# A selective state-space layer on one core: B as diagonal matrices in the matmul that turns dt*u, one resident identity for the sum, chunk-outer order

## The chip, the cores and the metric

The kernel runs on one core of one Trainium2 chip, as one program with five engines: TensorE (PE; its weight loads are PEld), VectorE (DVE), ScalarE (ACT), GpSimd (POOL) and SyncE (SP), which issues the transfers. The metric is the device time of one execution, in microseconds. All arithmetic is f32.

## The reference

Four batches of x, each 512 steps of time T by D=256. The condition gives shift, scale and gate; then comes a layer normalisation, a Mamba block with DI=512 channels and N=16 states, and the gated residual.

```python
ada = einsum('bc,ec->be', silu(c), ada_w) + ada_b
shift, scale, gate = split(ada, 3, axis=1)
xn = _layernorm(x, ln_g, ln_b) * (1.0 + scale[:, None, :]) + shift[:, None, :]
xz = einsum('bsd,ed->bse', xn, in_proj_w)
x_in, z = split(xz, 2, axis=-1)
u = silu(causal_conv(x_in, conv_w, 4 taps) + conv_b)
x_dbl = einsum('bsd,ed->bse', u, x_proj_w)          # 64 + 16 + 16 columns
dt_r, B, C = split(x_dbl, [64, 64 + 16], axis=-1)
dt = softplus(einsum('bsr,dr->bsd', dt_r, dt_proj_w) + dt_proj_b)
A = -exp(A_log)
def step(h, inp):                                    # over the 512 steps
    dt_t, B_t, C_t, u_t = inp
    dA = exp(dt_t[:, :, None] * A)
    h = h * dA + (dt_t * u_t)[:, :, None] * B_t[:, None, :]
    return h, einsum('bdn,bn->bd', h, C_t)
y = (ys + u * D_param) * silu(z)
out = x + gate[:, None, :] * einsum('bsd,ed->bse', y, out_proj_w)
```

## The kernel before

The 512 channels are C=4 chunks of 128, one channel to a partition, with time along the row. A **unit** is one batch b, one state n and one chunk c: 256 units. Each unit takes a chain over the engines:

- ACT makes d_a = exp(dt * A) (line 687), 128x512.
- dt*u is kept turned (dtu_rows, time on the partitions), where B is a number per partition. ACT (line 378) or DVE (line 380) multiplies four pieces of 128 steps by it into v_buf, and PE turns the result back with four transposes against the identity into dbu_ps (line 570). The table DVE_V says which pieces DVE takes.
- DVE scans: h = d_a * h + dbu (line 805), the first operand in SBUF and the second in PSUM.
- POOL multiplies h by C, spread over the partitions (c_rep, loaded from DRAM): line 460.
- PE adds the product into y_ps by four accumulating transposes (line 589). The product is the stationary operand and the identity the moving one, so y comes out with time on the partitions. y starts as the turned u*D (DVE line 777, PE line 582).

Units run with n outside and c inside, so that all four chunks have their sum open at once: four y_ps banks, two dbu_ps banks and two work_ps banks fill PSUM. After a batch DVE gates (line 815), PE turns back (line 537), ACT copies (line 671), and PE multiplies by w_out (line 542).

The rest of a batch, its prologue, is spread between the units of the batch before it: statistics and normalised x on DVE (lines 736, 750), in-projection (PE line 505), the four-tap convolution (first tap ACT line 638, three taps DVE line 761), silu (ACT line 605), z (PE line 510, ACT line 643), x_dbl (PE line 516), dt (PE line 520; softplus as Abs, Exp, Ln on ACT, lines 656, 619, 621, and a DVE maximum-add, line 769), dt*u (POOL line 470) and its turning (PE line 533, ACT line 667).

Everything is written by hand as a list: put(pos, engine, ...) gives each step a position counted in units, the list is sorted, and each engine works through its own steps in that order. Nothing overtakes; a step that waits holds all that stands behind it on its engine. Rings bound how far engines run apart: RA=6 d_a, RH=5 h, RP=8 products. A silu needs another function table than exp, so preload_act_table_set stands around the silu stage (line 611).

Of the kernel before, what the change touches and what calls it, by code (L numbers as in the profile page):

```python
# [5 lines left out]
def mamba_block(nc, x_rows, x_cols, c_cols, vectors, ada_w, in_x_w, in_z_w, x_proj_w, dt_proj_w, out_w, out_cols):  # L6

# [16 lines left out]
    R = dt_proj_w.shape[0] - 1  # L24
# [5 lines left out]
    U = N * C  # L30


    at = {}
    col = 0
    for name, width in (("ln_g", DC), ("ln_b", DC), ("ada_b", EA), ("conv_w", C * TAPS), ("conv_b", C),
                        ("d_param", C), ("a_log", C * N)):
# [11 lines left out]
    S = BATCHES * N  # L48

    ctx = ExitStack()  # L50
    with ctx:
# [10 lines left out]
        w_dt = sb("w_dt", [R + 1, DI])  # L62
        w_out = sb("w_out", [P, C, D])
        ident = sb("ident", [P, P])
        v_buf = sb("v_buf", [P, RV, KT, DI])

        w_ada = v_buf[:].rearrange("p a k d -> p (a k d)")[:, 0:CC * EA * P].rearrange("p (c e) -> p c e", c=CC)
# [15 lines left out]
        xh = sb("xh", [P, KT, D])  # L83
        xn = sb("xn", [P, 2, DC, T])
        u = sb("u", [P, C, T])
        dt_rank = sb("dt_rank", [R + 1, T])
        bc = sb("bc", [P, T])
        soft = sb("soft", [P, SOFT, T])
        dt = sb("dt", [P, 2, C, T])
        dtu = sb("dtu", [P, C, T])  # L90
        dtu_rows = sb("dtu_rows", [P, 2, KT, DI])
        bc_rows = sb("bc_rows", [P, 2, KT, 2 * N])
        z_rows = sb("z_rows", [P, KT, DI])
        c_rep = sb("c_rep", [P, RC, T])
        d_a = sb("d_a", [P, RA, T])
        h = sb("h", [P, RH, T])
        prod = sb("prod", [P, RP, T])
        yg = sb("yg", [P, KT, DI])
        yg_cols = sb("yg_cols", [P, C, T])
        o_sb = sb("o_sb", [P, DC, T])  # L100
# [3 lines left out]
        y_ps = [ctx.enter_context(nc.psum_tensor(f"y_ps{k}", [P, DI], F32)) for k in range(KT)]  # L104
        dbu_ps = [ctx.enter_context(nc.psum_tensor(f"dbu_ps{i}", [P, T], F32)) for i in range(2)]
        work_ps = [ctx.enter_context(nc.psum_tensor(f"work_ps{i}", [P, T], F32)) for i in range(2)] + y_ps + dbu_ps

# [9 lines left out]
        loaded_x = [sem(f"loaded_x{i}") for i in range(2)]  # L117
        loaded_xt = sem("loaded_xt")
        c_stored = sem("c_stored")
        c_loaded = [sem(f"c_loaded{i}") for i in range(RC)]  # L120
        out_stored = sem("out_stored")

        pick_ready = sem("pick_ready")
        ident_zero = sem("ident_zero")
        ident_ready = sem("ident_ready")
        cond_ready = sem("cond_ready")
        ada_mm = sem("ada_mm")
        mod_step = sem("mod_step")
# [5 lines left out]
        KINDS = {"xt": DC, "in": C, "z": KT, "xp": 1, "dt": C, "bct": 1, "b_rep": 1, "du": KT, "yt": C, "o": DC}  # L134
        STEPS = {"in": DC, "z": DC, "xp": C, "o": C}
        made = {k: sem(f"{k}_made") for k in KINDS}
        taken = {k: sem(f"{k}_taken") for k in KINDS}
        dt_ready = taken["dt"]
        rank_ready = sem("rank_ready")
# [723 lines left out]
```

## Time and profile before

| | us |
|---|---|
| median of 3 runs | 472.9 (472.44 to 475.47) |
| the profiled execution, first to last instruction (the only time recorded of it) | 470.3 |
| DVE busy | 415.9 |
| PE busy / ACT busy / POOL busy | 413.9 / 375.1 / 353.4 |
| first scan starts | 44.65 |
| last of the 256 scans ends | 458.3 |

The busy share of an engine is an average over a start of some 45 us in which nothing is scanned, a long middle part, and an end of 12 us. In the middle part an operation's own duration overlaps the next one's start, so the time that it takes from its engine is read from the starts of neighbours rather than from its mean duration.

### The profile page before, as it was taken

The page shows a single profiled execution, that of the slowest core. Times are in us where ns is not written, and L with a number is a line of the kernel's source. Part 1 is how long each engine was busy: PE and PEld are TensorE (multiplying, and loading weights), DVE is VectorE, ACT ScalarE, POOL GpSimd, SP SyncE. Part 2 cuts the span into 40 slices and gives each one's busy share as a digit, 9 for nine tenths or more (in the row PEclk, how much of TensorE's full clock was granted, in tenths as well). Part 3 has the DMA queues.
Part 4 walks back from the last instruction along what each step waited for, and adds up shares of the span by engine and source line. Part 5 has one row for each costly group of instructions (what it writes and reads, how often), then busy time and mean ns, then how long its engine had stood idle before and what let it go on. Part 6 is the DMA issues. An engine that isn't in the chain of part 4 may idle for free.

```text
span 470.3 us, 7640 instructions
## 1 busy us (share of the span) xinstructions
PE 413.9 (88%) x2600; PEld 309.5 (66%) x2600; DVE 415.9 (88%) x493; ACT 375.1 (80%) x583; POOL 353.4 (75%) x280
## 2 busy tenths in 40 slices
PE   7999598998785988998899898998899899989797
PEld 7536476576674866676676675676776796766573
DVE  3677989799999899699999999699999998997992
ACT  1466888899895799799996699799998799796941
POOL 1000576699998767699998777589999899897990
PEclk9795899999998899999999999999999999999999
DMA  8504011031111101011021311110112411310001
GB/s 265 169 24 160 17 30 45 24 94 45 47 45 45 44 26 45 24 47 47 27 64 53 105 46 37 33 47 27 42 47 79 118 49 48 135 46 23 1 0 46
DMA packets 16260, 27.22 MB, mean 58 GB/s; under 512 B 1757, under 2 KB 5469, under 8 KB 16222
## 3 DMA queue, kind: packets, MB, share of 16 engines
q1 hardware_dynamic: 16222, 26.74, 17.9%
q8 instruction: 21, 0.34, 0.3%
q14 instruction: 17, 0.14, 0.1%
HBM read 24.51 MB, written 2.23 MB: 57 GB/s over the span
## 4 chain that ended last, share of the span: by engine, by line
PE 35%; DVE 30%; ACT 19%; issue 10%; POOL 3%; DMA 1%; DVEq 0%; SPq 0%; ACTq 0%; POOLq 0%
DVE h L805 20%; PE dbu_ps L570 9%; ACT d_a L687 8%; PE y_ps L589 8%; ACT v_buf L378 5%; PE work_ps L510 5%; PE work_ps L542 4%; DVE u L761 3%; POOL prod L460 3%; DVE v_buf L380 2%; ACT soft L619 2%; PE work_ps L516 2%; ACT soft L656 1%; DMA v_buf<-in_ada_w 1%; DVE yg L815 1%
## 5 line engine op out<-in xcount | busy, mean ns | idle before, releaser
L460 POOL TENSOR_TENSOR prod<-h,c_rep 128x512 f32<-128x512 f32 x256 | 332.6, 1325 | 92.6 <-DVE h L805 69.5
L805 DVE TENSOR_TENSOR_SCAN h<-d_a,dbu_ps 128x512 f32<-128x512 f32 x252 | 294.2, 1203 | 24.6 <-PE dbu_ps L570 22.9
L570 PE MATMUL dbu_ps<-ident,v_buf 128*128 128x128 f32 x1008 | 159.8, 282 | 42.2 <-DVE h L805 35.8
L687 ACT ACTIVATE d_a<-dt,a_neg 128x512 f32<-128x512 f32 x256 | 179.4, 716 | 4.9 <-DVE h L805 4.7
L570 PEld LDWEIGHTS dbu_ps<-ident,v_buf 128*128 128x128 f32 x1008 | 112.9, 142 | 71.7 <-DVE h L805 50.4
L589 PE MATMUL y_ps<-ident,prod 128*128 128x128 f32 x1024 | 155.0, 275 | 0.0
L589 PEld LDWEIGHTS y_ps<-ident,prod 128*128 128x128 f32 x1024 | 123.9, 142 | 43.2 <-issue 38.5
L378 ACT ACTIVATE v_buf<-dtu_rows,bc_rows 128x512 f32<-128x512 f32 x188 | 134.0, 713 | 1.7 <-DVE h L805 0.8
L380 DVE TENSOR_SCALAR v_buf<-dtu_rows,bc_rows 128x512 f32<-128x512 f32 x64 | 34.5, 543 | 0.0
L510 PE MATMUL work_ps<-w_z,xn 128*128 128x512 f32 x64 | 31.1, 598 | 1.3 <-DVE u L761 1.3
L542 PE MATMUL work_ps<-yg_cols,w_out 128*128 128x512 f32 x64 | 31.6, 593 | 0.0
L761 DVE SCALAR_TENSOR_TENSOR u<-work_ps,vec,u 128x511 f32<-128x511 f32 (+2 forms) x36 | 26.6, 740 | 0.8
L505 PE MATMUL work_ps<-xn,w_x 128*128 128x512 f32 x48 | 24.6, 594 | 0.0
L631 ACT ACTIVATE xn<-work_ps,ln_shift,ln_scale 128x512 f32<-128x512 f32 x8 | 6.2, 777 | 21.3 <-PE work_ps L500 21.2
L638 ACT ACTIVATE u<-work_ps,vec 128x512 f32<-128x512 f32 x12 | 9.4, 780 | 11.7 <-PE work_ps L505 7.5
L643 ACT ACTIVATE z_rows<-work_ps 128x512 f32<-128x512 f32 x16 | 9.4, 598 | 10.8 <-PE work_ps L510 10.7
L510 PEld LDWEIGHTS work_ps<-w_z,xn 128*128 128x128 f32 x64 | 10.7, 190 | 8.8 <-issue 6.0
L470 POOL TENSOR_TENSOR dtu<-dt,u 128x512 f32<-128x512 f32 x12 | 16.2, 1349 | 0.0
L464 POOL TENSOR_TENSOR rstd<-var_eps,minus_half 128x4 f32<-128x4 f32 x4 | 4.4, 1094 | 12.8 <-DVE var_eps L743 12.6
L520 PE MATMUL work_ps<-dt_rank,w_dt 65*128 65x512 f32 x24 | 12.6, 606 | 1.0 <-DVE dt L769 1.0
L815 DVE TENSOR_TENSOR yg<-y_ps,z_rows 128x512 f32<-128x512 f32 x16 | 10.7, 669 | 2.4 <-PE y_ps L589 2.3
L667 ACT COPY dtu_rows<-work_ps 128x512 f32<-128x512 f32 x12 | 7.0, 585 | 6.9 <-PE work_ps L533 6.4
(81 smaller groups left out, 298.9 us busy)
## 6 DMA issues: line engine op xcount, KB each, us to landing
c_rep<-c_dram SPq DMA_DIRECT2D x64, 256.0 KB, 3.2
x_sb<-in_x_rows SPq DMA_DIRECT2D x4, 512.0 KB, 4.0
xt_sb<-in_x_cols SPq DMA_DIRECT2D x4, 512.0 KB, 3.8
out_cols<-o_sb SPq DMA_DIRECT2D x8, 256.0 KB, 2.1
v_buf<-in_ada_w SPq DMA_DIRECT2D x3, 512.0 KB, 7.1
w_x<-in_in_x_w SPq DMA_DIRECT2D x1, 512.0 KB, 7.3
w_z<-in_in_z_w SPq DMA_DIRECT2D x1, 512.0 KB, 8.7
w_out<-in_out_w SPq DMA_DIRECT2D x1, 512.0 KB, 9.6
```

The source lines that it names most:

```text
L378: op = nc.scalar.activation(dst, src, ACT.Copy, scale=scale)
L380: op = nc.vector.tensor_scalar(dst, src, scale, None, ALU.mult)
L460: nc.gpsimd.tensor_tensor(prod[:, i % RP, :], h[:, i % RH, :], c_rep[:, s % RC, :], ALU.mult).then_inc(prod_ready, 1)
L470: nc.gpsimd.tensor_tensor(dtu[:, c, :], dt[:, b % 2, c, :], u[:, c, :], ALU.mult).then_inc(dtu_ready, 1)
L505: last = nc.tensor.matmul(ps[:], lhsT=w_x[:, step, j * P:(j + 1) * P], rhs=xn[:, b % 2, step, :], start=first, stop=final)
L510: last = nc.tensor.matmul(ps[:], lhsT=xn[:, b % 2, step, j * P:(j + 1) * P], rhs=w_z[:, step, :], start=first, stop=final)
L542: last = nc.tensor.matmul(ps[:], lhsT=w_out[:, step, j * P:(j + 1) * P], rhs=yg_cols[:, step, :], start=first, stop=final)
L570: last = nc.tensor.transpose(dbu_ps[i % 2][:, k * P:(k + 1) * P], v_buf[:, v_slot(b * N + n), k, c * P:(c + 1) * P], ident[:])
L589: last = nc.tensor.matmul(y_ps[c][:, k * P:(k + 1) * P], lhsT=prod[:, i % RP, k * P:(k + 1) * P], rhs=ident[:], is_transpose=True, start=F ...
L687: nc.scalar.activation(d_a[:, i % RA, :], dt[:, b % 2, c, :], ACT.Exp, scale=a_neg[:, c * N + n:c * N + n + 1]).then_inc(da_ready, 1)
L761: nc.vector.scalar_tensor_tensor(u[:, j, delay:T], ps[:, 0:T - delay], vec[:, w:w + 1], u[:, j, delay:T], ALU.mult, ALU.add).then_inc(take ...
L805: nc.vector.tensor_tensor_scan(h[:, i % RH, :], d_a[:, i % RA, :], dbu, 0.0, ALU.mult, ALU.add).then_inc(scan_done, 1)
```

## The change

1. **B as diagonal matrices.** v_buf and its 252 multiplications on ACT and DVE go. Per batch and pair of states j (J=8 pairs) a tile diag holds, for each of four pieces of time, a 128x256 matrix whose columns are the identity times B of state 2j and of state 2j+1, interleaved. PE then multiplies dtu_rows (stationary) by diag (moving, 256 columns) four times, and gets dbu of both states, interleaved in two PSUM banks. The scan reads it with a step of two elements. diag is made once per batch and pair: by ACT (eight activations of 128 columns each), DVE or POOL (two operations of 512 columns each).
2. **Pairs.** The product is one POOL operation of 1,024 elements for two units (a **group**, 128 of them). The last one is DVE's.
3. **One identity for the sum.** The identity is the stationary operand and the product moves, in two matmuls of 512 columns; y keeps channels on the partitions, so turning y back and its copies go. u*D becomes one matmul with a diagonal of D.
4. **Chunk-outer order.** Order is batch, chunk, pair, state. Two y_ps banks suffice, four banks hold dbu_ps; C of a whole batch stays in c_rep (8 loads of 512 KB a batch in place of 16 of 256 KB).
5. **Softplus** is one activation from its own function table, and dt's bias an operand of it. DVE's maximum-add goes, and so does DVE's u*D.
6. **Convolution.** In batch 0 chunks 1 and 3 are convolved on PE with diagonals that POOL makes; all other chunks take three DVE taps as before.
7. Rings: RA=6 d_a, RH=3 and RP=3 groups. x_sb, xn and xt_sb are single now, and dt*u of batches 1 to 3 is written where x was.

The core of the diff:

```diff
-    LAG = 6
-    RA, RH, RP = 6, 5, 8
-    RV, RC = 3, 6
-
-    DVE_V = (0, 0, 0, 0, 0, 0, 0, 4, 0, 4, 0, 0, 4, 0, 3, 0)
-    SOFT = 4
+    RA, RH, RP = 6, 3, 3
+    RD = J + 2
+    RU, RT, RW = 6, 6, 6
+    SUM_LAG = 4.3
     WARM_UP = 22
+    PE_CONV = ((1, 3), (), (), ())
+    DIAG_0 = ("dve", "dve", "pool", "pool", "pool", "dve", "act", "act")
+    DIAG_N = ("act", "act", "act", "dve", "act", "act", "dve", "act")
...
+            silu = front + 32
+            put(silu, "act", "silu_table")
+            for half in range(2):
+                put(silu + 0.1 + 0.1 * half, "act", "silu_u", half, b)
+            for c in range(C):
+                put_stage(silu + (-1.3, -0.4, 2.4, 3.3)[c], "z", c, b, 0.3)
+                put(silu + 0.4 + 0.1 * c, "act", "z", c, b)
+            put(silu + 0.9, "act", "exp_table")
...
+            soft = silu + 11
+            put(soft, "act", "softplus_table")
+            for c in range(C):
+                put_stage(soft + (-2.2, -1.4, 1.2, 2)[c], "dt", c, b)
+                put(soft + 0.1 + 0.1 * c, "act", "dt", c, b)
+                put(soft + 3 + 1.5 * c, "pool", "dtu", c, b)
+                put_stage(soft + 6 + 1.5 * c, "du", c, b)
...
+                for j in range(J):
+                    g = group_no(b, c, j)
+                    put(2 * g - 1.95 if g > 1 else -3 + 0.1 * g, "pe", "dbu", b, c, j)
+                    put(2 * g + 2 + SUM_LAG, "pe", "sum", b, c, j)
+                    put(2 * g + 2, "pool" if g < G - 1 else "dve", "prod", b, c, j)
+                    for n in range(2):
+                        i = 2 * g + n
+                        put(i, "dve", "scan", b, c, j, n)
+                        put(i - RA + 1 if i >= RA else -70 + i, "act", "exp", b, c, j, n)
+                put((q + 1) * PASS + SUM_LAG + 1.4, "dve", "gate", b, c)
...
+            if engine == "act":
+                for k in range(KT):
+                    for n in range(2):
+                        op = nc.scalar.activation(diag[:, slot, k, :, n], ident[:], ACT.Copy, scale=bc_rows[:, j, k, n:n + 1])
+            else:
+                eng = nc.vector if engine == "dve" else nc.gpsimd
+                for n in range(2):
+                    op = eng.tensor_tensor(diag[:, slot, :, :, n], ident[:].unsqueeze(1).broadcast_to([P, KT, P]),
+                                           bc_rows[:, j, :, n].unsqueeze(2).broadcast_to([P, KT, P]), ALU.mult)
...
+                    nc.gpsimd.tensor_tensor(prod[:, g % RP].rearrange("p n t -> p (n t)"),
+                                            h[:, g % RH].rearrange("p n t -> p (n t)"), c_rep[:, j, :],
+                                            ALU.mult).then_inc(prod_ready, 1)
...
+                    for k in range(KT):
+                        op = nc.tensor.matmul(dbu_ps[g % 2][:, k * 2 * P:(k + 1) * 2 * P], lhsT=rows[:, k, :],
+                                              rhs=diag[:, (b * J + j) % RD, k].rearrange("p t n -> p (t n)"), start=True, stop=True)
...
+                    for n in range(2):
+                        op = nc.tensor.matmul(y_ps[(b * C + c) % 2][:], lhsT=ident[:], rhs=prod[:, g % RP, n, :], start=False,
+                                              stop=(j == J - 1 and n == 1), skip_group_check=True)
...
+                    nc.scalar.activation(dt[:, q % RT, :], ps, ACT.Softplus,
+                                         bias=vec[:, at["dt_b"] + j:at["dt_b"] + j + 1]).then_inc(taken["dt"], 1)
...
+                    dbu = dbu_ps[g % 2][:].rearrange("p (t n) -> p n t", n=2)[:, n, :]
+                    nc.vector.tensor_tensor_scan(h[:, g % RH, n, :], d_a[:, i % RA, :], dbu, 0.0, ALU.mult,
+                                                 ALU.add).then_inc(scan_done, 1)
```

How the order moves at the places that matter. **ScalarE, the silu stage of batch 1**, inside batch 0. Before (d_a is the exp of a unit, u the silu, z_rows the silu of z):

```order
L378 ACTIVATE v_buf<-dtu_rows,bc_rows 128x512
L611 ACT_TABLE_LOAD
L605 ACTIVATE u<-u 128x2048
L643 ACTIVATE z_rows<-work_ps 128x512 x2
L611 ACT_TABLE_LOAD
L687 ACTIVATE d_a<-dt,a_neg 128x512 x5
L378 ACTIVATE v_buf<-dtu_rows,bc_rows 128x512
```

And now, with sz in the place of z_rows:

```order
L758 ACTIVATE d_a<-dt,a_neg 128x512 x4
L653 ACT_TABLE_LOAD
L758 ACT_TABLE_LOAD
L758 ACTIVATE d_a<-dt,a_neg 128x512
L688 ACT_TABLE_LOAD
L688 ACTIVATE u<-u 128x1024 x2
L722 ACTIVATE sz<-work_ps 128x512 x4
L659 ACT_TABLE_LOAD
L758 ACTIVATE d_a<-dt,a_neg 128x512 x7
```

The table change and the exp of unit 37 have the same position, so that exp falls behind the load of the silu table: the exp table is loaded again for it, and the silu table once more after it. Four loads stand where two did. **ScalarE, the softplus stage**, 11 units on, has the same form, where before it needed no table:

```order
L656 ACT_TABLE_LOAD
L758 ACT_TABLE_LOAD
L758 ACTIVATE d_a<-dt,a_neg 128x512
L731 ACT_TABLE_LOAD
L731 ACTIVATE dt<-work_ps,vec 128x512 x4
L659 ACT_TABLE_LOAD
```

The one exp between the loads is unit 48's. **GpSimd, where dt*u of batch 1 is multiplied.** Before (dtu is the output):

```order
L460 TENSOR_TENSOR prod<-h,c_rep 128x512 x34
L470 TENSOR_TENSOR dtu<-dt,u 128x512
L460 TENSOR_TENSOR prod<-h,c_rep 128x512
L470 TENSOR_TENSOR dtu<-dt,u 128x512
L460 TENSOR_TENSOR prod<-h,c_rep 128x512 x5
L470 TENSOR_TENSOR dtu<-dt,u 128x512
L460 TENSOR_TENSOR prod<-h,c_rep 128x512 x2
L470 TENSOR_TENSOR dtu<-dt,u 128x512
```

And now (x_sb is where dt*u goes):

```order
L474 TENSOR_TENSOR prod<-h,c_rep 128x1024 x19
L403 TENSOR_TENSOR x_sb<-dt,u 128x512
L474 TENSOR_TENSOR prod<-h,c_rep 128x1024
L403 TENSOR_TENSOR x_sb<-dt,u 128x512
L474 TENSOR_TENSOR prod<-h,c_rep 128x1024
L403 TENSOR_TENSOR x_sb<-dt,u 128x512
L474 TENSOR_TENSOR prod<-h,c_rep 128x1024
L403 TENSOR_TENSOR x_sb<-dt,u 128x512
```

The four multiplications stood with one, five and two products between them; now a single product, of twice the size, stands between each two of them.

## Rows read from the trace of the kernel before

**Rows 1.** The page: busy time of each engine, its share and instructions.

```profile
PE 413.9 (88%) x2600; PEld 309.5 (66%) x2600; DVE 415.9 (88%) x493; ACT 375.1 (80%) x583; POOL 353.4 (75%) x280
```

**Rows 2.** Busy time of each engine by stretch, then clock, DMA share, GB/s.

```profile
0.00:72.80 72.80, 61.77 (x267) 42.72 (x268) 51.70 (x87) 43.54 (x70) 21.09 (x24) 0.84 0.34 111
...
72.80:458.30 385.50, 343.50 (x2305) 262.40 (x2304) 361.49 (x404) 329.83 (x511) 331.07 (x255) 0.99 0.15 48
...
458.30:470.30 12.00, 8.66 (x33) 4.39 (x31) 2.74 (x4) 1.76 (x3) 1.27 (x1) 1.00 0.12 45
```

**Rows 3.** The same view, for the scans alone, over the middle stretch.

```profile
72.80:458.30 385.50, 282.59 (x242) 0.99 0.15 48
```

**Rows 4.** Waits of VectorE, 72.8 to 458.3: total us, times, longest.

```profile
DVE h L805 <- PE dbu_ps L570: 21.2, 24, 2.2
```

**Rows 5.** Timeline, VectorE at the start: start us, us from first to last, count.

```profile
24.44 4.54 DVE L761 SCALAR_TENSOR_TENSOR u<-y_ps,vec,u 128x511 f32<-128x511 f32 x6 [0.22 <-ACT u L638]
...
31.40 0.68 DVE L724 COPY dt_rank<-dbu_ps 64x512 f32<-64x512 f32 x1 [2.41 <-PE dbu_ps L516]
...
44.65 1.22 DVE L805 TENSOR_TENSOR_SCAN h<-d_a,v_buf 128x512 f32<-128x512 f32 x1
```

**Rows 6.** Groups of operations, shapes apart: busy us, mean ns, idle before.

```profile
L460 POOL TENSOR_TENSOR prod<-h,c_rep 128x512 f32<-128x512 f32 x256 | 332.6, 1325 | 92.6 <-DVE h L805 69.5
...
L380 DVE TENSOR_SCALAR v_buf<-dtu_rows,bc_rows 128x512 f32<-128x512 f32 x64 | 34.5, 543 | 0.0
...
L777 DVE TENSOR_SCALAR u<-u,vec 128x512 f32<-128x512 f32 x12 | 9.7, 806 | 0.0
...
L769 DVE SCALAR_TENSOR_TENSOR dt<-work_ps,soft 128x512 f32<-128x512 f32 x12 | 7.8, 672 | 0.0
...
L773 DVE TENSOR_TENSOR dtu<-dt,u 128x512 f32<-128x512 f32 x4 | 2.8, 692 | 0.1
```

**Rows 7.** Timeline of VectorE in the middle stretch.

```profile
143.11 1.34 DVE L777 TENSOR_SCALAR u<-u,vec 128x512 f32<-128x512 f32 x1
...
149.62 2.43 DVE L750 TENSOR_SCALAR xh<-x_sb,mean_var,rstd 128x256 f32<-128x256 f32 x4
...
165.86 2.29 DVE L761 SCALAR_TENSOR_TENSOR u<-work_ps,vec,u 128x511 f32<-128x511 f32 x3
...
168.06 4.54 DVE L805 TENSOR_TENSOR_SCAN h<-d_a,dbu_ps 128x512 f32<-128x512 f32 x4
```

**Rows 8.** Timeline of GpSimd in the middle stretch.

```profile
169.35 4.98 POOL L460 TENSOR_TENSOR prod<-h,c_rep 128x512 f32<-128x512 f32 x4 [2.06 <-DVE h L805]
...
230.40 14.91 POOL L460 TENSOR_TENSOR prod<-h,c_rep 128x512 f32<-128x512 f32 x11
```

**Rows 9.** Timeline of ScalarE through a silu stage.

```profile
187.46 1.28 ACT L611 ACT_TABLE_LOAD   x1
...
190.49 1.91 ACT L605 ACTIVATE u<-u 128x2048 f32<-128x2048 f32 x1
...
195.18 0.60 ACT L643 ACTIVATE z_rows<-work_ps 128x512 f32<-128x512 f32 x1 [1.14 <-PE work_ps L510]
...
195.79 1.28 ACT L611 ACT_TABLE_LOAD   x1
...
197.09 3.18 ACT L687 ACTIVATE d_a<-dt,a_neg 128x512 f32<-128x512 f32 x5
```

**Rows 10.** Timeline of VectorE in the same stage.

```profile
194.32 1.22 DVE L805 TENSOR_TENSOR_SCAN h<-d_a,dbu_ps 128x512 f32<-128x512 f32 x1 [2.23 <-PE dbu_ps L570]
...
197.90 1.22 DVE L805 TENSOR_TENSOR_SCAN h<-d_a,dbu_ps 128x512 f32<-128x512 f32 x1 [1.99 <-PE dbu_ps L570]
```

**Rows 11.** Timeline of TensorE: matmuls of 512 columns, and four transposes.

```profile
463.36 3.60 PE L542 MATMUL work_ps<-yg_cols,w_out 128*128 128x512 f32 x8
...
447.22 0.60 PE L589 MATMUL y_ps<-ident,prod 128*128 128x128 f32 x4
```

**Rows 12.** Timeline of VectorE at the end: the last gating.

```profile
460.97 0.69 DVE L815 TENSOR_TENSOR yg<-y_ps,z_rows 128x512 f32<-128x512 f32 x1 [2.13 <-PE y_ps L589]
```

More of the change, by code:

```diff
@@ L322, in mamba_block, with group_no @@
[L322 to L331 removed]
+        def group_no(b, c, j):
+            return (b * C + c) * J + j
@@ L335, in work_of @@
             return [what for _, _, e, what in order if e == engine]
-        before = {}
-        last = [None] * len(work_ps)
-        for what in work_of("pe"):
-            if what[0] in KINDS and what[3] == 0:
-                key = what[:3]
-                bank = work_ps.index(bank_of[key])
-                before[key], last[bank] = last[bank], key
-        def du_of(b):
-            return u if b else yg_cols
-        def nth(kind, j, b):
-            return b * KINDS[kind] + j + 1
-        def unit_no(b, n, c):
-            return place[b, n, c]
@@ L357, in v_slot @@
-        def v_slot(s):
-            return (s + RV - 1) % RV
-        v_ready = {"act": v_act, "dve": v_dve}
-        def v_count(s, engine):
-            return sum(v_engine(i, k) == engine for i in range(1, s + 1) for k in range(KT))
-        def dbu_count(i):
-            return i + 1 - C
-        block = ctx.enter_context(nc.Block())
-        def scale_by_b(eng, done, b, n, k):
-            scale = bc_rows[:, b % 2, k, n:n + 1]
-            src, dst = dtu_rows[:, b % 2, k, :], v_buf[:, v_slot(b * N + n), k, :]
-            if eng is nc.scalar:
-                op = nc.scalar.activation(dst, src, ACT.Copy, scale=scale)
-            else:
-                op = nc.vector.tensor_scalar(dst, src, scale, None, ALU.mult)
-            op.then_inc(done, 1)
@@ new lines, in mamba_block @@
+        bank_of = {}
+        previous = {}
+        turn = 0
+        holder = [("xp", 0, 0), ("bct", 0, 0)]
+        for what in work_of("pe"):
+            if what[0] not in made or what[3] > 0:
+                continue
+            kind, j, b = what[:3]
+            if b == 0 and (kind, j) in own and kind != "z":
+                bank_of[kind, j, b] = own[kind, j]
+                previous[kind, j, b] = before.get((kind, j)) and (*before[kind, j], 0)
+            else:
+                bank_of[kind, j, b] = work_ps[turn][:]
+                previous[kind, j, b], holder[turn] = holder[turn], (kind, j, b)
+                turn = 1 - turn
@@ L540, in stage @@
                         pe.wait_ge(loaded_w_out, 16)
[L541 to L543 removed]
+                    pe.wait_ge(gated, b * C + step + 1)
+                    op = nc.tensor.matmul(ps, lhsT=w_out[:, step, j * P:(j + 1) * P], rhs=sz[:, b % 2, step, :],
+                                          start=first, stop=final)
@@ new lines, in stage @@
+                if kind == "silu_first":
+                    bias = vec[:, at["conv_b"] + j:at["conv_b"] + j + 1]
+                    if j in PE_CONV[0]:
+                        act.wait_ge(made["conv"], nth("conv", j, 0))
+                        nc.scalar.activation(u_of(j, 0), bank_of["conv", j, 0], ACT.Silu, bias=bias).then_inc(u_ready, 1)
+                    else:
+                        act.wait_ge(taps_done, tap_no(j, 0) + 1)
+                        nc.scalar.activation(u_of(j, 0), u_of(j, 0), ACT.Silu).then_inc(u_ready, 1)
+                    return
@@ new lines, in stage @@
+                if kind == "silu_u":
+                    for c in (2 * j, 2 * j + 1):
+                        if c in PE_CONV[b]:
+                            act.wait_ge(taken["conv"], conv_no(c, b) - len(PE_CONV[0]) + 1)
+                        else:
+                            act.wait_ge(taps_done, tap_no(c, b) + 1)
+                    slot = (b * C + 2 * j) % RU
+                    both = u[:, slot:slot + 2, :]
+                    nc.scalar.activation(both, both, ACT.Silu).then_inc(u_ready, 2)
+                    return
```

853 lines of the change are left out of this document (443 added, 410 removed).

## The prediction, made before the change was run

> **What bounds the kernel now.** I read the page first: DVE is busy 88% of the span, PE 88%, ACT 80%, POOL 75% [rows 1]. The reader is to see that no engine is full, so the averages settle nothing. The stretches come next [rows 2]. From 72.8 us, where 14 scans are done, to 458.3, where all are, 242 scans run in 385.5 us, and DVE is busy 361.5 of these, more than PE, POOL and ACT. It is idle 24.0 us, and the waits say for what: 21.2 us, in 24 waits of up to 2.2 us, for dbu [rows 4]. So the middle stretch is DVE's own work plus a few pile-ups upstream, and I forecast it as such: DVE's work anew, plus DVE's waits anew. Scans are 282.6 us of DVE's work [rows 3]; 79 us are something else, and that is what the change can take. The start (first scan at 44.65 [rows 5]) and the end (12.0 us after the last scan [rows 2]) are chains over several engines.
>
> Adjoining operations overlap by some 0.08 us: three taps show 2.29 us but the next scan starts 2.20 after them, and four scans show 4.54, 1.11 apart [rows 7]. I subtract 0.08 from each mean.
>
> **The terms, in the middle stretch.**
>
> *B on DVE goes.* 64 multiplications, 60 in the stretch, at 0.543 - 0.08: 27.8 us. *Softplus's maximum-add goes*: 12 x (0.672 - 0.08) = 7.1. *u\*D goes*: 12 x (0.806 - 0.08) = 8.7 [rows 6]. Together 43.6 us off the bounding engine.
>
> *Diagonals come to DVE.* Two tiles a batch for three batches, each two operations of 512 columns: 12 operations. With both inputs in SBUF such an operation takes 0.69 us while POOL rests [rows 6]: 0.61 net. What it costs beside POOL: the 0.46 us tensor_scalar showed 1.34 beside a running product [rows 7], 0.9 us of waiting for a 1.25 us product. Products now last some 2.45 us, so a wait is between 0 and 2.4 us; I take 1.2, once a pair: 6 x (1.22 + 1.2) = 14.5. The two normalisations of x (2.43 us [rows 7] with one such wait inside) get 1.2 more each: 2.4. By the Trainium skill (SBUF — State Buffer, "Who interferes with whom") a DVE operation with two SBUF inputs and a GpSimd operation that reads SBUF lock each other out for the whole instruction. The rule speaks against this change, since a product of double length locks for twice as long; the trace agrees in that 0.46 becomes 1.34. By its worst case, a whole product's wait each time, the sum would be some 10 us higher.
>
> *Convolution*: for batches 1 to 3 it stays three taps a chunk, 0. But at the comparable scan (below) one chunk's taps are still due: +2.2.
>
> DVE's work after scan 14 becomes 361.5 - 43.6 + 14.5 + 2.4 + 2.2 = 337.0 us.
>
> *POOL.* Four products follow one another in 4.98 us, 1.24 each, and 11 in 14.91, 1.35 each, beside DVE's multiplications [rows 8]. One of double size is bounded by 2.3 (half of a fixed part saved) and 2.7 us; I take 2.45, twice the quiet row less a little. 32 a batch are 78 us, plus four dt\*u and a power: 85, under DVE's 337 / 242 x 64 = 89 a batch.
>
> *PE.* Eight matmuls of 512 columns take 3.60 us, 0.43 apart; four transposes of 128 show 0.60, also some 0.43 of PE [rows 11]. dbu of a group is 1,024 columns, the sum 1,024: 1.7 us a group, as now. Turning y back is saved; I cost PE's time at nothing, since DVE covers it. *ACT* loses three quarters of the multiplications by B and gains some 160 activations of 128 columns; it leaves the balance, except in bursts.
>
> **The bursts.** ACT can be ahead of the scans by RA=6 units, 6 x 1.12 = 6.7 us. *Silu stage* (T=0 when scan 31 ends; PE, ACT and DVE are near the same position of the list). ACT: two loads at 1.28 until 2.2; exp 37, 2.9; load, 4.2; silu of 2 x 1024 in 2.0, 6.2; z0, z1 at 0.55, 7.3; z2, z3 wait for PE's banks, 9.3; load, 10.6; exp 38, 11.2 (load, silu, z and exp by [rows 9]). PE: z2 needs the bank that z0 frees at 6.8; z3 and a step of x_dbl follow, then dbu of units 38 and 39, then the sum of group 15, for which the gate ahead of scan 38 waits: 10.9. Scan 38 starts at 11.5, not 7.3: **4.2 us** of waiting. The stage now costs 2.23 + 1.99 us and a little [rows 10], so this is even.
>
> *Softplus stage*, new. Again four loads, after exp 47, which scan 41 lets go at 17.6: 18.3, two loads 20.8, exp 48 21.5, load 22.8, and dt0 is taken at 23.5 on the same clock. Behind it on PE stand dt2, a sum, dt3, then dbu of units 48 and 49, ready at 26.3; DVE was there at 22.9: **3.5 us**. On POOL the first dt\*u stands ahead of the product of units 44 and 45 and waits for dt0 too. From 23.6 on POOL works off product and dt\*u in turn, 2.45 + 1.25 us each, four times, then two products: to 38.5 for the product that lets scan 56 start (RH=3), where DVE alone would be 2.5 to 3 us earlier: **2.7 us**. Together 10.4 us a batch, three times: 31.2. For the rest (the reload of x only after the last dt\*u is turned, 0.8 twice; diagonals and a POOL that is slower than two bare scans in the last batch; single dbu waits) I take 5. Waits are 36 us, against 24.0 now.
>
> **Start.** Two chunks' taps go to PE, so that the last 4.54 us of taps before x_dbl halve and x_dbl is copied some 3 us before 31.40 [rows 5]. Softplus is one activation in place of three and a DVE step; dt\*u of chunk 0 alone is turned. Then: copy 28.5, dt 30.5, dt\*u 31.2, ACT finishes dt1 to dt3 and loads the exp table until 34.3, dtu_rows 34.9, dbu 35.9: first scan near 36, not 44.65. But there follow on ACT six exps (3.7 us), 16 activations of 128 columns (3.5 at 0.22, between a quarter of z's 0.60 and a half [rows 9]), three exps, three loads, z0: 48.6. PE holds z2, z3, a turn of dt\*u and of x ahead of dbu for scan 8: near 54. Similar dependences (turned x, ACT, PE) hold scan 10 to 59, and scan 14 starts near **66**, against 72.8; I give this term 3 us either way.
>
> **End.** y needs no turning and copying; after the last scan: product on DVE 1.1, two matmuls, gate 0.69 [rows 12], two matmuls, o, the store: 9 us for 12.0.
>
> **Sum.** 66 + 337 + 36 + 9 = 448 us against the profiled execution's 470.3. The median of the runs lies 2.6 us above that execution: **451**.
>
> **Rivals.** A measurement of this kernel can tell about 1% from no change: 468.2 to 477.6.
>
> 1. *As summed*: 442 to 462 by the bounds of waits, start and diagonals. Chance 0.60.
> 2. *The bursts are hidden.* ACT has more room than before, and if PE's z and dt steps find their banks free, half of the 31 us vanish: 435. Against: the loads stand in the order, and today's stage, with half as many, already waits 4 us. 0.15.
> 3. *The scan pays for its strided read*, slower than before. Each scan reads PSUM with a step of two elements over two banks. No row shows such a read. A scan takes 1.11 us for 512 elements, where a tap with a PSUM input takes 0.73, so the read has room; that speaks against it. It decides from (473 - 451) / 256 = 0.086 us a scan; at 0.18 the time is 497. 0.08.
> 4. *Products cost more than twice.* At 2.9 us POOL needs 93 us for the last batch, where DVE needs 80 (89 less 12 taps), and longer chains after each softplus: +13 and +8, 472, no change. Today's rows end at 2 x 1.35. 0.06.
> 5. *Table changes cost more than their load.* The row at 195.79 takes 1.28 and the next exp starts 1.30 later [rows 9]: nothing hidden. If each load hid as much again, 4 x 1.28 = 5.1 us would come to each of six bursts: +31, 482. The Trainium skill (ScalarE: Activation LUTs, "What ACT_TABLE_LOAD costs") puts a drain of 1.38 us beside a load of 1.28. The trace shows the load and no such drain. 0.03.
> 6. *Other waits of an untried order*, PE's chain at the start above all: 460 to 480. 0.08.
>
> **Range and chances.** The likeliest is the first: 451. 438 to 468 holds it, most of the second and part of the sixth, about 8 in 10. Faster: 0.60 + 0.15 + half of the sixth = 0.79. Within 1%: the fourth, the rest of the sixth and a slice of the third, 0.10. Slower: 0.11.
>
> **What will show it.** Scan: mean 1203 ns again (third rival if 1290 or more). Product of 1,024: 2.4 to 2.6 us. First scan near 36 us, the fourteenth before 66. DVE busy after that about 337, idle 36, in pairs of gaps: some 4 us ahead of scan 38 of each batch, 3.5 ahead of scan 48, then DVE waiting on products up to 56. Twelve diagonal operations with one in two stretched to 1.5 us or more. Table loads at 1.28 us, 33 of them. Wrong would be a POOL busier than DVE in the middle stretch, or gaps that sit elsewhere.

## The result, and the profile after

The changed kernel takes 627.35 us (median of 4 runs, 626.26 to 629.87). The kernel before, run beside it, takes 472.67 (469.43 to 475.47). The ratio is 1.328, with a 95% interval of 1.3215 to 1.3346. I had forecast 451. The profiled execution took 626.26, and its span is 624.5. A few executions of the kernel before and of one experiment ran over 1.5% longer than the fastest of the same kernel; all medians, ranges and ratios here leave them out.

The page of the changed kernel, the line on busy time that answers to [rows 1], then the line on the clock TensorE was granted in forty slices, and the shares of the engines in the chain that ended last:

```profile
PE 605.4 (97%) x1996; PEld 365.3 (59%) x1996; DVE 383.3 (61%) x401; ACT 320.7 (51%) x542; POOL 336.3 (54%) x164
...
PEclk8899899999999999999999999999999999999999
...
PE 92%; DVE 3%; ACT 2%; issue 1%; DMA 1%; POOL 0%; SPq 0%; DVEq 0%; ACTq 0%; POOLq 0%
```

Everything but TensorE has become lighter, as the sum said: DVE 383 us for 416, ACT 321 for 375, POOL 336 for 353. TensorE has gone from 414 to 605. The averages, which settled nothing before, settle it here: one engine is full, and it makes up 92% of the chain.

Busy time by stretch, PE, PEld, DVE, ACT, POOL, which answers to [rows 2] (then the granted clock, DMA share and GB/s):

```profile
80.00:200.00 120.00, 120.00 (x408) 74.22 (x407) 78.03 (x84) 69.45 (x116) 69.63 (x33) 1.00 0.10 36
200.00:340.00 140.00, 139.95 (x464) 84.55 (x463) 89.54 (x93) 79.26 (x139) 77.21 (x36) 1.00 0.10 35
```

No idle time on PE, at the full clock. The waits of all engines, the largest, with what ended them (total us, times, longest), which answer to [rows 4]:

```profile
POOL prod L474 <- PE y_ps L633: 204.8, 104, 7.1
ACT d_a L758 <- DVE h L839: 139.2, 133, 4.5
DVE h L839 <- PE dbu_ps L622: 116.0, 71, 7.7
...
DVE sz L854 <- PE y_ps L633: 57.3, 14, 7.1
```

Every engine waits for PE, or for one that does. GpSimd waits 205 us for a place in the ring of products, that is, for the sums. DVE's 116 us for dbu stand against 22.9 in the kernel before, 21.2 of them in its middle stretch [rows 4]. The two groups of matmuls that it is about, with two groups of the kernel before under them (out<-in, shapes, count of records, busy us, mean ns, idle before):

```profile
L622 PE MATMUL dbu_ps<-diag,dtu_rows 128*128 128x256 f32 x1024 | 242.9, 380 | 4.8 <-DVE ada L783 2.9
L633 PE MATMUL y_ps<-prod,ident 128*128 128x512 f32 x512 | 240.2, 593 | 0.0
```

```profile
L589 PE MATMUL y_ps<-ident,prod 128*128 128x128 f32 x1024 | 155.0, 275 | 0.0
L542 PE MATMUL work_ps<-yg_cols,w_out 128*128 128x512 f32 x64 | 31.6, 593 | 0.0
```

Here the reader has to count. The changed code writes four dbu matmuls for each of 128 groups: 512. The trace has 1,024 records of them. It writes 256 sums, and there are 512 records. So each of these matmuls is two records. In the kernel before, the code writes four transposes for each of 256 units, 1,024, and there are 1,024 records: one each. But the output matmul is written 4 x 2 x 4 = 32 times and has 64 records: two each. A transpose is one record of 0.11 us for 128 columns. A float32 matmul that computes is two records, each 0.43 us for 512 columns. The timeline of TensorE shows the price, start and us from first to last, in the steady stretch:

```profile
302.26 1.88 PE L633 MATMUL y_ps<-prod,ident 128*128 128x512 f32 x4
303.98 1.89 PE L622 MATMUL dbu_ps<-diag,dtu_rows 128*128 128x256 f32 x8
305.80 1.12 PE L569 MATMUL work_ps<-xdbl,w_dt 64*128 64x512 f32 x2
```

From start to start the two sums of a group take 1.72 us and its dbu 1.82: 3.5 us a group, where I had put 1.7. The extra 1.72 us, 128 times, is 220 us of PE (as an estimate; the clock was full in this stretch).

### The profile page after: what moved, and what is told of

The parts are those of the page before. It is cut to its first block, busy times and chain, and to the rows that moved or that the text cites. A ratio compares the mean times of both kernels' runs of the same rounds, so it can differ in the third digit from the quotient of the medians.

```text
span 624.5 us, 5785 instructions
## 1 busy us (share of the span) xinstructions
PE 605.4 (97%) x1996; PEld 365.3 (59%) x1996; DVE 383.3 (61%) x401; ACT 320.7 (51%) x542; POOL 336.3 (54%) x164
## 4 chain that ended last, share of the span: by engine, by line
PE 92%; DVE 3%; ACT 2%; issue 1%; DMA 1%; POOL 0%; SPq 0%; DVEq 0%; ACTq 0%; POOLq 0%
PE y_ps L633 35%; PE dbu_ps L622 34%; PE work_ps L582 4%; PE work_ps L556 4%; PE work_ps L545 3%; PE work_ps L561 2%; PE work_ps L569 2%; PE y_ps L603 2%; DVE diag L391 1%; PE dbu_ps L551 1%; PE work_ps L577 1%; PE y_ps L545 1%; PE y_ps L509 1%; DMA x_sb<-in_x_rows 1%; PE work_ps L538 1%
## 5 line engine op out<-in xcount | busy, mean ns | idle before, releaser
L474 POOL TENSOR_TENSOR prod<-h,c_rep 128x1024 f32<-128x1024 f32 x127 | 299.5, 2359 | 233.4 <-PE y_ps L633 204.8
L839 DVE TENSOR_TENSOR_SCAN h<-d_a,dbu_ps 128x512 f32<-128x512 f32 x256 | 296.9, 1204 | 116.1 <-PE dbu_ps L622 116.0
L622 PE MATMUL dbu_ps<-diag,dtu_rows 128*128 128x256 f32 x1024 | 242.9, 380 | 4.8 <-DVE ada L783 2.9
L633 PE MATMUL y_ps<-prod,ident 128*128 128x512 f32 x512 | 240.2, 593 | 0.0
L622 PEld LDWEIGHTS dbu_ps<-diag,dtu_rows 128*128 128x128 f32 x1024 | 192.5, 190 | 81.3 <-issue 55.6
L633 PEld LDWEIGHTS y_ps<-prod,ident 128*128 128x128 f32 x512 | 97.0, 190 | 75.6 <-issue 67.5
L387 ACT ACTIVATE diag<-ident,bc_rows 128x128 f32<-128x128 f32 x160 | 48.9, 399 | 0.0
L556 PE MATMUL work_ps<-xn,w_z 128*128 128x512 f32 x64 | 30.7, 623 | 2.6 <-ACT sz L722 2.6
L582 PE MATMUL work_ps<-sz,w_out 128*128 128x512 f32 x64 | 30.1, 592 | 0.0
L391 DVE TENSOR_TENSOR diag<-ident,bc_rows 128x512 f32<-128x512 f32 x18 | 23.3, 1337 | 0.0
L556 PEld LDWEIGHTS work_ps<-xn,w_z 128*128 128x128 f32 x64 | 12.7, 199 | 17.9 <-issue 14.8
L582 PEld LDWEIGHTS work_ps<-sz,w_out 128*128 128x128 f32 x64 | 12.2, 190 | 14.0 <-issue 13.9
L603 PE MATMUL y_ps<-u,d_diag 128*128 128x512 f32 x32 | 16.3, 592 | 0.0
```

The lines of the kernel that those rows point to most:

```text
L387: op = nc.scalar.activation(diag[:, slot, k, :, n], ident[:], ACT.Copy, scale=bc_rows[:, j, k, n:n + 1])
L391: op = eng.tensor_tensor(diag[:, slot, :, :, n], ident[:].unsqueeze(1).broadcast_to([P, KT, P]), bc_rows[:, j, :, n].unsqueeze(2).broadcas ...
L474: nc.gpsimd.tensor_tensor(prod[:, g % RP].rearrange("p n t -> p (n t)"), h[:, g % RH].rearrange("p n t -> p (n t)"), c_rep[:, j, :], ALU.m ...
L556: op = nc.tensor.matmul(ps, lhsT=w_z[:, step, j * P:(j + 1) * P], rhs=xn[:, step, :], start=first, stop=final)
L582: op = nc.tensor.matmul(ps, lhsT=w_out[:, step, j * P:(j + 1) * P], rhs=sz[:, b % 2, step, :], start=first, stop=final)
L603: nc.tensor.matmul(y_ps[q % 2][:], lhsT=d_diag[:, c, :], rhs=u_of(c, b), start=True, stop=False, skip_group_check=True).then_inc(y_started, 1)
```

## The experiments

### float32r for both matmuls (both_1pass)

The operands of both matmuls are declared float32r, a type with which a matmul is one record. What produces them (ACT, DVE and GpSimd) writes them in that type, and two staging tiles of the start share other memory; the order is the same. By the Trainium skill (FP8 and Floating Point Precision, "TensorE Precision Notes") there is a reduced FP32 that truncates what it reads to FP22; no run here measures what that loses.

```diff
-  nc.tensor.matmul(dbu_ps[...], lhsT=rows[:, k, :], rhs=diag[:, slot, k]...)
+  nc.tensor.matmul(dbu_ps[...], lhsT=VIEW(rows[:, k, :]), rhs=VIEW(diag[:, slot, k]...))
-  nc.tensor.matmul(y_ps[...], lhsT=ident[:], rhs=prod[:, g % RP, n, :], ...)
+  nc.tensor.matmul(y_ps[...], lhsT=ident_r[:], rhs=VIEW(prod[:, g % RP, n, :]), ...)
```

> The changed kernel with the operands of dbu and of the sum rounded to float32r; nothing else in the matmuls' shapes or the order is touched (two staging tiles share other memory). Theory A, a full f32 matmul streams its columns in two records of 0.43 us per 512 columns, so that a group of two units costs TensorE 3.44 us, and TensorE is the bound: with float32r a group costs 0.9 to 1.7 us, TensorE's busy time falls from 605 by 220 to 330 us, the span comes down from 624 to 455 to 480 us, and VectorE is the bound again. Theory B, the chunk-outer order and what stands in line behind what cause the waits: the order is the same, so the span stays within 3% of 624. Theory C, the strided scan: the scan's mean would have to be long, it was 1204 ns, so nothing changes either.

Measured: 490.72 us (490.4 to 493.24, 4 runs) beside 471.2 for the kernel before, ratio 1.0417 (1.038 to 1.0455). 137 of the 155 us are gone. I had expected a span of 455 to 480, and it is 488.6. The page's line on busy time, and the same two groups as above:

```profile
PE 358.6 (73%) x1228; PEld 208.5 (43%) x1228; DVE 387.5 (79%) x401; ACT 316.7 (65%) x542; POOL 337.1 (69%) x165
```

```profile
L630 PE MATMUL dbu_ps<-diag,dtu_rows 128*128 128x256 f32 x512 | 119.7, 363 | 85.3 <-DVE h L850 84.8 <-DVE ada L794 0.3
L644 PE MATMUL y_ps<-prod,ident_r 128*128 128x512 f32 x256 | 99.9, 478 | 2.1 <-POOL prod L482 1.7 <-DVE prod L857 0.4
```

512 and 256 records, as many as are written. PE's busy time fell by 247 us. PE now waits 85 us for DVE's scans: the bound has changed sides. What remains, 490.7 in place of 451, is the prediction's own error, and this run lets it be read term by term (below).

### One of the two alone (sum_1pass, dbu_1pass)

The same edit for the sum alone, and for dbu alone.

> Only the sum's matmuls in float32r. Theory A: TensorE loses 0.86 to 1.29 us of each of 128 groups, 110 to 165 us, and stays the bound or nearly: 470 to 515 us. Theory B: no change, 610 to 625. If the cost lay in dbu alone (256 columns, its four weight loads), no change either.

> Only dbu's matmuls in float32r. Theory A: the same 110 to 165 us as for the sum, if the columns set the cost; less if the four weight loads of 0.19 us do (then 40 to 100 us less than the sum's change gives). Theory B: no change.

Measured: 520.83 and 526.22 us, one run each. PE is busy 466.0 us (90% of the span) and 461.7 (88%). The sum's half takes 107 us off and dbu's 101, both less than the 110 to 165 I expected, and the two together 137: with one half gone PE is no longer full, and the second half brings less than the first. dbu's half has four weight loads a group where the sum's has two matmuls on one identity, and the two gains lie 5 us apart, not 40 to 100, which points to the columns as the cost.

### The same cost put into the kernel before (before_sum_mm)

The kernel before, in its own order, its four accumulating transposes a unit replaced by one float32 matmul of 512 columns on the identity. Time and channels then lie the other way round in its y, so the output is not the reference's; the work of the other engines is the same.

```diff
-  for k in range(KT):
-      nc.tensor.matmul(y_ps[c][:, k*P:(k+1)*P], lhsT=prod[...], rhs=ident[:], is_transpose=True, ...)
+  nc.tensor.matmul(y_ps[c][:], lhsT=ident[:], rhs=prod[:, i % RP, :], ...)
```

> The kernel before with one part alone: the sum as one f32 matmul of 512 columns against a resident identity in place of four accumulating transposes. The layout of y is then not the one that the gate takes, so the values of y are not the reference's; the work of all other engines is unchanged. Theory A: TensorE pays 0.86 us a unit in place of 0.43, 104 us in the middle stretch on top of 343 busy: 447 where 385 are there, so the span rises from 470 to between 530 and 560 us. Theory B, or a resident identity that saves weight loads at an even price of columns: within 2% of 470.

Measured: 515.52 us (512.19 to 517.5, 4 runs), ratio 1.0946 (1.0902 to 1.0989). The kernel's new order, its pairs, its tables and its diagonals are all absent here, and still 44 us are lost. I had expected 530 at least. The miss can be read from the two pages. 256 x 0.43 us would be 110 us more of PE, but its busy time rose by 75 only, from 413.9 to 489.0: a group of four transposes already counts 0.60 us of busy time for 0.43 us of pitch [rows 11]. And of the 56 us that PE was idle in the span [rows 1] 35 were used up. 75 less 35 is the 40 us by which the span grew, from 470.3 to 510.3.

```profile
PE 489.0 (96%) x2088; PEld 280.3 (55%) x2088; DVE 421.9 (83%) x493; ACT 375.9 (74%) x583; POOL 353.6 (69%) x280
```

### The disputed cost by itself (probe)

> The kernel with both matmuls in float32r, and behind its last sum five runs of TensorE operations with nothing to wait for; their results are used by nobody. 24 float32 matmuls of 512 columns on the identity, 24 on changing weights, 24 float32r ones of 512 columns, 96 float32 transposes of 128 columns, 24 float32 matmuls of 128 columns. Theory A (a float32 matmul that computes goes through the array twice, a transpose and a float32r matmul once): 24 x 0.86 = 20.6 us and 48 records; the same on changing weights; 24 x 0.22 = 5.3 us, 24 records (float32r); 96 x 0.107 = 10.3 us, 96 records (transposes); 24 x 0.215 = 5.2 us, 48 records. At full clock, twice that at the lower level. Theory A2 (two records, but what costs is the change of weights between them): 512 columns on one identity would be well under 0.86 and under the row on changing weights. The rest of the kernel ends as in the float32r kernel, near 489; in all near 530.

The timeline of TensorE at the end of that run:

```profile
485.14 20.76 PE L652 MATMUL dbu_ps<-prod,ident 128*128 128x512 f32 x48
505.74 20.76 PE L654 MATMUL dbu_ps<-prod,d_diag 128*128 128x512 f32 x48
525.94 6.05 PE L656 MATMUL dbu_ps<-prod,ident_r 128*128 128x512 f32 x24
531.83 10.64 PE L658 MATMUL dbu_ps<-ident,prod 128*128 128x128 f32 x96
542.31 5.52 PE L660 MATMUL dbu_ps<-prod,ident 128*128 128x128 f32 x48
```

All at full clock. A float32 matmul of 512 columns takes 20.6 / 24 = 0.86 us, on one identity as on changing weights. That pair alone does not exclude the weight load (theory A2), since the trace has a weight load of 0.19 us for every record, also where the identity stays. What excludes it is the last row: 128 columns of float32, with the same two records and two loads a matmul, take (547.8 - 542.3) / 24 = 0.23, a quarter of 0.86, so the cost grows with the columns. That is twice a transpose. In float32r 512 columns take 0.23: of the 24 records the first takes 0.79 us, and each later one comes 0.23 after the last. Four transposes of 128 take 0.44. So for the same 512 columns: float32r 0.23, float32 transposes 0.44, float32 matmul 0.86. (The whole run took 549.89 us, one run, where I had written near 530; the five runs are 62.7 us, and my own terms for them already added up to 62.) The Trainium skill (FP8 and Floating Point Precision, "TensorE Precision Notes") puts true FP32 at "4 passes through PE array". The rows come near it: 0.86 is 3.7 times 0.23, though the profile shows two records and not four. A transpose, also in float32, costs half of the 0.86.

### ACT's table loads, with PE out of the way (tables) and with PE full (after_tables)

An exp stood at the same list position as the change to the silu or softplus table. The list put the change first, so exp pulled its own table back in, and the next silu the other: four loads where two do.

```diff
-            put(silu, "act", "silu_table")
+            put(silu + 0.05, "act", "silu_table")
-            put(soft, "act", "softplus_table")
+            put(soft + 0.05, "act", "softplus_table")
-            put(3, "act", "silu_table")
+            put(3.05, "act", "silu_table")
```

> The float32r kernel (488.6 us of span, 14.8 DVE us waited for dbu in bursts of up to 5.9) with three list positions moved by 0.05, so that the exp that had stood between the change to the silu or softplus table and the first activation of that table goes ahead of the change. Two loads fewer per burst, seven bursts: 14 loads, 18 us of ACT. My bursts theory (ACT's loads set the waits ahead of scans 38 and 48 of each batch): each burst shrinks by up to 2.6 us, 10 to 16 us off the time, 475 to 480. Rival (the bursts wait for PE's z and dt banks, ACT's loads lie beside that): under 4 us off, 487 to 490.

Measured, on float32r: 475.57 us (473.98 to 479.62, 9 runs) beside 472.25, ratio 1.0084 (1.005 to 1.0118), where both_1pass had 1.0417: 15 us off. DVE's waits for dbu fell from 40.5 to 23.1 us. In the silu stage of batch 1 the wait for dbu fell from 3.71 to 2.47. The timeline of DVE through the softplus stage of batch 1, in both_1pass and then in tables:

```profile
134.77 4.55 DVE L850 TENSOR_TENSOR_SCAN h<-d_a,dbu_ps 128x512 f32<-128x512 f32 x4 [0.50 <-PE dbu_ps L630]
145.25 1.22 DVE L850 TENSOR_TENSOR_SCAN h<-d_a,dbu_ps 128x512 f32<-128x512 f32 x1 [5.93 <-PE dbu_ps L630]
```

```profile
133.51 4.55 DVE L850 TENSOR_TENSOR_SCAN h<-d_a,dbu_ps 128x512 f32<-128x512 f32 x4 [0.50 <-PE dbu_ps L630]
138.41 1.22 DVE L850 TENSOR_TENSOR_SCAN h<-d_a,dbu_ps 128x512 f32<-128x512 f32 x1 [0.34 <-PE dbu_ps L630]
```

The wait is put down to PE, and PE had nothing to do with it: PE stood at a step that needed a bank which ACT frees after its loads. A name in the list of waits is the last link, not the cause.

> The changed kernel with its float32 matmuls, and the three list positions moved by 0.05 that took 15 us off the float32r kernel: 14 table loads less, 18 us of ACT. Theory A (TensorE is the bound, busy 97% of the span): ACT's time lies beside PE's, the time moves by -5 to 0 us, 622 to 628, at most what the start gains. Theory B (the order's waits make the loss): some 15 us off, 612.

Measured, on float32: 624.42 us (621.9 to 625.63, 4 runs), ratio 1.3186 (1.3066 to 1.3307), against 1.328. The same 14 loads are gone, and nothing that can be measured with them. The edit is worth 15 us when DVE and ACT's chain is the bound and nothing when PE is.

### Towards a kernel that beats both (tuned, tuned_d, tuned_e)

tuned adds to tables: the convolution on PE in float32r, the turn of dt\*u of chunk 0 ahead, z of batch 0 and the normalisation of batch 1 six scans later, dt\*u of later batches three scans apart, and the partial output products ahead of the last sums; the steps around these (statistics, in-projection, reload of x, ada's gate) move with them.

```diff
-                put_stage((1.2, 2, 4.2, 5)[c], "z", c, 0, 0.3)
+                put_stage((7.2, 8, 10.2, 11)[c], "z", c, 0, 0.3)
-                put(soft + 3 + 1.5 * c, "pool", "dtu", c, b)
+                put(soft + 3 + 3 * c, "pool", "dtu", c, b)
-            put_stage(-84, "du", 0, 0)
+            put_stage(-84.75, "du", 0, 0)
```

> The same as the one before, and: the two convolutions of batch 0 on PE in float32r (7.0 us of PE at the start become some 3.5 or less), the turn of dt*u of chunk 0 ahead of dt1 to dt3's tail, z of batch 0 and the normalisation of batch 1 some six scans later, dt*u of later batches three scans apart instead of 1.5, the partial output products ahead of the last sums. Expected: first scan near 45 (49.8 now), the fourteenth near 74 (84.5), tail 10 instead of 14.8, bursts 2 us a batch less: 480 - 10 - 5 - 5 = 460, between 452 and 470. If what holds the start is not PE and ACT's list but POOL's products, the fourteenth scan stays at 82 or later and the time near 472.

Measured: 473.10 us (468.39 to 475.05, 8 runs), ratio 1.0004 (0.9966 to 1.0042). Not the 460 I expected. The timeline of DVE at the start shows where the gain went:

```profile
43.85 4.54 DVE L852 TENSOR_TENSOR_SCAN h<-d_a,dbu_ps 128x512 f32<-128x512 f32 x4
...
66.45 4.55 DVE L852 TENSOR_TENSOR_SCAN h<-d_a,dbu_ps 128x512 f32<-128x512 f32 x4 [4.57 <-PE dbu_ps L632]
79.41 2.33 DVE L852 TENSOR_TENSOR_SCAN h<-d_a,dbu_ps 128x512 f32<-128x512 f32 x2 [8.40 <-PE dbu_ps L632]
```

The first scan starts at 43.85 where tables has it at 51.71, and 14 scans are done at 71.0 for 84.9. But then DVE waits 8.4 us: the z stage, with its loads and its two banks, was moved and not removed (in tables it stood before 71.01, with 6.48 us). 18 scans are done at 86.1 for 89.4. So 10.6 of 13.9 us are given back within four scans. At the end the partial output products now stand in one block, and the last product waits 3.85 us behind them.

tuned_d puts one of the two diagonal tiles a batch that DVE made on ACT, three scans earlier.

```diff
-    DIAG_N = ("act", "act", "act", "dve", "act", "act", "dve", "act")
+    DIAG_N = ("act", "act", "act", "act", "act", "act", "dve", "act")
```

> The same as tuned with one diagonal tile a batch on DVE instead of two, the other on ACT (seven there, from three scans earlier). Three pairs of DVE operations of 3.4 us go: 10 us off DVE. If DVE's work is the bound of the middle: 6 to 10 us under tuned. Rival (ACT, with 2.45 us a tile between scans 48 and 70, then cannot keep its six exps ahead): no gain, or up to 8 us slower than tuned, seen as DVE waiting for d_a.

Measured: 465.18 us (462.55 to 466.65, 4 runs), ratio to the kernel before 0.984 (0.9787 to 0.9893). That is 8 us under tuned, within the 6 to 10 expected. DVE's diagonals fell from 30.7 us to 18.9, all its busy time from 391.6 to 382.0; its waits for d_a rose from 3.4 to 5.2. This is the work term: what leaves DVE in the middle stretch leaves the time, nearly in full.

tuned_e spreads the partial output products of the last batch over its last 33 scans, and puts z0 and z1 ahead of silu of u.

```diff
-                put(UNITS + (-3 if c < C - 1 else SUM_LAG + 3) + 0.1 * c + 0.01 * i, "pe", "o", i, last, c)
+                put(UNITS + (-33, -18, -8, SUM_LAG + 3)[c] + 1.9 * i * (c < C - 1) + 0.01 * i, "pe", "o", i, last, c)
-                put(silu + 0.1 + 0.1 * half, "act", "silu_u", half, b)
+                put(silu + 0.3 + 0.1 * half, "act", "silu_u", half, b)
...
-                put(silu + 0.4 + 0.1 * c, "act", "z", c, b)
+                put(silu + (0.1, 0.2, 0.6, 0.7)[c], "act", "z", c, b)
```

> tuned_d (463.2 us of span) with two moves. The partial output products of the last batch are spread over its last 33 scans, so that they no longer stand in one block ahead of the last sums: the last product waits 3.85 us less, the tail ends 3 to 4 us sooner. And in each silu stage z0 and z1 go ahead of silu of u, so that PE's two banks are free while ACT is at silu of u: the 3.5 us of waiting ahead of a gate in each stage shrink by 1 to 3 us, three times. Expected 455 to 461; rival for the second move (PE's z2 and z3 wait for the same bank turn anyway, or x_dbl now comes later and lengthens the softplus stage by as much): 459 to 462.

Measured: 465.49 us (464.47 to 466.72, 4 runs), ratio 0.9838 (0.9766 to 0.991): no gain. The gate's wait in the first silu stage did shrink, from 3.48 to 2.10 us. In the tail the block is gone, but the last four records of the output matmul cost more. TensorE's timeline, tuned_d and then tuned_e:

```profile
457.89 1.98 PE L592 MATMUL work_ps<-sz,w_out 128*128 128x512 f32 x4 [0.78 <-DVE sz L867]
```

```profile
457.84 3.78 PE L592 MATMUL work_ps<-sz,w_out 128*128 128x512 f32 x4 [0.78 <-DVE sz L867]
```

The granted clock from 455 us to the end is 1.00 in the first and 0.66 in the second. From 451 to 455 us PE had been busy 4.00 of 4 us in the first and 0.99 in the second. So what was won by clearing the block was paid back at the lower of the two levels, 1.2 GHz. The start of tuned_e was also 1.5 us later (first scan 46.20 for 44.65), by waits that its edits do not touch, so how much each move is worth by itself stays open.

tuned_d and tuned_e are the fastest kernels here, 1.6% under the kernel before (both intervals lie below 1), at the price of float32r operands in the sums, in dbu and in the first batch's convolution. Neither of the two versions with float32 throughout came near: the change wants 2,048 columns of computing matmuls a group, 3.44 us, and 128 groups of that are 440 us of PE alone. A float32 version that keeps the transposes for the sum was not run; by the rows it would need 1.72 + 0.86 us a group, an estimate of 330 us of PE.

## Why the prediction was wrong, point by point

- **PE's term, the step that failed.** "Eight matmuls of 512 columns take 3.60, 0.43 apart" [rows 11]. The row counts eight records, and the code writes four matmuls there. 0.43 us is the price of half a matmul, and of four transposes of 128 in full. From this came "1.7 us a group, as now" and "I cost PE's time at nothing, since DVE covers it". With 0.86 a matmul of 512 columns, the same rows give 413.9 + 128 x 1.72 = 634 us of PE's busy time, in a kernel whose other engines need some 450. 605.4 was measured. Turning y back, 64 transposes, explains only 7 us of the difference; the rest is likely that the 413.9 counts each group of four transposes at 0.60 us for 0.43 of pitch, which no run separates. The forecast would have been above 600.
- **No rival held it.** The six rivals concerned DVE, ACT, POOL and waits of the order; of PE the sixth named only the chain at the start, and without a price. PE was 88% busy, as busy as DVE, and replaced its cheapest operation by its dearest. That called for a rival on PE with a price from rows.
- **The other terms, with PE out of the way.** With PE made cheap (both_1pass), the remaining terms can be compared, with one reserve: PE ran at a mean clock of 0.83 there, and what of the waits and of the end is due to that is not shown. They add up to the difference of 41 us between the summed span, 448, and the measured 488.6:

| term | predicted | both_1pass |
|---|---|---|
| 14 scans done, scan 14 starts | 66 | 85.7 |
| DVE's work after that | 337 | 343.7 |
| DVE's idle time after that | 36 | 44.4 |
| end, after the last scan | 9 | 14.8 |

```profile
85.70:473.80 388.10, 284.48 (x1016) 172.15 (x1016) 343.69 (x335) 271.12 (x468) 301.11 (x135) 0.83 0.13 44
473.80:488.60 14.80, 10.00 (x20) 4.36 (x20) 4.33 (x5) 0.00 (x0) 1.09 (x1) 0.88 0.09 36
```

- **Start**, the largest of these misses: 19.7 us, 13.8 of them by the first scan (49.80 in both_1pass). I had x_dbl copied at 28.5 and the first scan near 36; in the changed kernel they are at 39.69 and 51.09:

```profile
39.69 0.69 DVE L790 COPY xdbl<-work_ps 96x512 f32<-96x512 f32 x1 [8.93 <-PE work_ps L561]
...
42.98 5.88 DVE L391 TENSOR_TENSOR diag<-ident,bc_rows 128x512 f32<-128x512 f32 x4
...
51.09 1.22 DVE L839 TENSOR_TENSOR_SCAN h<-d_a,dbu_ps 128x512 f32<-128x512 f32 x1 [2.15 <-PE dbu_ps L622]
```

  It is partly the same error: the two convolutions moved to PE are eight float32 matmuls, 16 records, 7.0 us one after the other, where I had seen taps leave DVE and x_dbl come some 3 us earlier than in [rows 5]. In float32r (tuned) x_dbl is copied at 34.75. Four diagonal operations on DVE ahead of the first scan took 5.88 us, and my chain had none.
- **End.** I had two matmuls behind the last gate. In both_1pass there are eight on PE after the last sum, 16 records, as six partial output products stand there in the list too:

```profile
476.87 8.43 PE L590 MATMUL work_ps<-sz,w_out 128*128 128x512 f32 x16
```

- **Waits.** I had 10.4 us a batch in the two bursts; in batch 1 both_1pass shows 3.71 + 2.09 in the silu stage and 0.50 + 5.93 + 0.38 in the softplus stage, some 12.6. The mechanism, ACT's loads and the banks behind them, held: taking half of the bursts' loads away took 15 us off. Its split was wrong, as the softplus stage costs more than my 3.5 and POOL's chain is not seen.
- **Diagonals on DVE.** 12 operations in the middle, put at 14.5 us, took 22.2 in both_1pass: 1.9 us each beside products of 2.4. Five of the six pairs took 3.0 to 3.4 us and one 5.64, against 1.3 for two such operations alone. So a pair waits 2.4 us on the mean, a whole product, where I had half of one. That is the worst case which the prediction drew from the Trainium skill's rule on the shared lock (SBUF — State Buffer, "Who interferes with whom"), and for these pairs the trace agrees with it: 6 x (1.22 + 2.4) = 21.7. The row that I had held beside the rule, 0.46 us becoming 1.34, is a tensor_scalar with one tensor input, so it was no test of an operation with two.
- **Right, and what it was worth.** The scan with its strided read takes 1204 ns (1203 before): the third rival is dead. The product of 1,024 takes 2359 ns, just under my 2.4 to 2.6: the fourth is too. The table load is 1283 ns 33 times, with the next exp right behind it: so is the fifth. None of it mattered while PE was full.

```profile
L474 POOL TENSOR_TENSOR prod<-h,c_rep 128x1024 f32<-128x1024 f32 x127 | 299.5, 2359 | 233.4 <-PE y_ps L633 204.8
L839 DVE TENSOR_TENSOR_SCAN h<-d_a,dbu_ps 128x512 f32<-128x512 f32 x256 | 296.9, 1204 | 116.1 <-PE dbu_ps L622 116.0
```

## What to carry to other kernels

Before you price an operation from a row, hold its count against the number that the code writes: eight records for four matmuls is the whole of this case. Transposes and matmuls on an identity look alike in a diff and differ by a factor of two in float32; when a change swaps one for the other on an engine that is 88% busy, the engine that "covers" it today is the first rival to work out. And an edit's worth depends on the bound: the same three table positions brought 15 us or nothing.

## What the runs showed of the hardware

- 512 columns on TensorE at full clock: 0.23 us in float32r, 0.44 as four float32 transposes, 0.86 as a float32 matmul, on one identity as on changing weights (probe).
- The mean granted clock was 0.992 in the changed kernel (PE busy 97%) and 0.832 in both_1pass (73%). The same float32 matmuls for z, 64 records, took 30.7 us in the first and 35.3 in the second. The last four records of the output took 1.98 us in tuned_d, where PE had been busy 4.00 us from 451 to 455, and 3.78 in tuned_e, where it had been busy 0.99.
- An activation of 128 columns with a pointer for its scale takes some 0.3 us (eight in 2.45 us), not the 0.22 I had drawn from longer ones; a diagonal tile is 2.45 us on ACT and 2 x 1.9 on DVE beside GpSimd (both_1pass).
